# GpSimd's breaks between fours of indirect transfers wait for three landings instead of four

## The chip, the cores and the metric

The kernel runs on one core of a Trainium2 chip. The metric is the device time of one execution in microseconds; the time of a kernel is the median of several executions.

## The reference

Two layers on 128 graphs of 128 nodes with 128 features each (16,384 tokens), all in float32.

```python
x = x + gnn(layernorm(x), adj)       # agg = eps*x + adj @ x; h = silu(rmsnorm(agg @ W1 + b1)); h @ W2 + b2
x = x + ffn(layernorm(x))

def ffn(x):                          # 16 experts, each token uses 2
    gate_logits = x @ gate_w + gate_b
    topk_vals, topk_idx = jax.lax.top_k(gate_logits, 2)
    topk_w = jax.nn.softmax(topk_vals, axis=-1)
    h = jax.nn.relu(jnp.einsum('bsh,ehf->bsef', x, w1) + b1)      # 128 -> 256
    expert_out = jnp.einsum('bsef,efh->bseh', h, w2) + b2         # 256 -> 128
    sel = jnp.take_along_axis(expert_out, topk_idx[:, :, :, None], axis=2)
    y = x + jnp.sum(topk_w[..., None] * sel, axis=2)
    return layernorm(y) * gamma + beta
```

## The kernel before, in words

The tokens are worked on in 32 groups of four graphs (512 tokens). All engines run programs of their own that meet at semaphores; each program is written out step by step, and an engine takes its instructions in that order.

**Groups (to about 460 us).** For each group SyncE loads x and adj. TensorE, VectorE and ScalarE do the graph layer, the second layernorm and the choice of two experts for each token. ScalarE writes the normalised rows twice into `rows`, a ring of three groups (L769): it may overwrite group g − 3 only when that group's scatters have landed (L765). VectorE's `offset` (L1017) has to be there as well. VectorE works out the slot of each token in a list of its expert (`slot_i`, L1102). GpSimd then scatters the group's rows into `dispatched` in HBM, eight indirect transfers of 128 rows (L491 to L497): four, a wait until all four have landed, four more. There is no wait for landings between two groups; GpSimd waits for the next group's slots (L488) and weights (L489).

**Tiles (about 440 to 906 us).** The lists are cut into 143 tiles of 256 rows of one expert. SyncE's `tile_step` (L395) reads a tile's place from a table in SBUF (L374), stores the result of an earlier tile into `results` (L392) and issues the loads of rows (L385) and weights (L387) four tiles ahead, in a ring of six. TensorE transposes (L654) and multiplies (L665, L675, L680), ScalarE applies the relu (L825), VectorE evicts with the weight and the skip (L1243, two instructions a tile, `t_out` counts the tiles). Before it evicts a tile, VectorE waits for the landing of the store three tiles earlier (L1238). The first 12 tiles come from groups below 22, so SyncE waits only for the scatters of these (L411); later ones for all (L427). ScalarE reads eight addresses out of `pad_row` between tiles 6 and 7 (L837).

**Ways back.** GpSimd gathers for each group the two results of each of its 512 tokens from `results`, again eight indirect transfers of 128 rows (L505 to L520). Ahead of a group stand waits: for a count of evicted tiles at groups 0, 2, 4, 6, 9, 12, 15, 18, 21 and 24 (L507, the counts are worked out on the chip; group 24, `ALONE`, needs all tiles), for the rows' places (L509), for a free buffer in a ring of nine (L511), and, up to group 23, for the landing of all eight transfers of the group before (L513). Inside a group up to 23 GpSimd waits after four transfers for their landing (L517). From group 24 on there are no waits for landings. VectorE adds the two rows (`add_up`, L1294) when all eight have landed, and then VectorE and ScalarE do the last layernorm. From tile 49 on these steps are mixed with the tiles, a group for every four tiles, up to group 22; the rest follows behind the last tile. SyncE stores the groups (L439).

`ring_of(name, n)` makes n semaphores, `count(i, n, per)` a count inside or outside of a loop. Each landing adds 16 to its semaphore.

Of the kernel before, what the change touches and what calls it, by code (L numbers as in the profile page):

```python
# [6 lines left out]
GB = 4  # L7
NG = NB // GB
# [4 lines left out]
TOPK = 2  # L13
# [7 lines left out]
RING = 3  # L21
# [5 lines left out]
EARLY_AT = 22  # L27
# [8 lines left out]
RINGM = 9  # L36
# [2 lines left out]
PLACES_AT = (EARLY, 44, 52, 64, 76, 88, 100)  # L39
ROOM_M = 6  # L40
BURST = 4
NQ = NS * E
WROW = F + FC
LN_EPS = 1e-5
# [3 lines left out]
def gnn_moe(nc, x, adj_t, eps, w1, b1, rms_w, w2, b2, gate_w, gate_b, w_exp, w2_exp, b2_exp, gamma, beta, out):  # L48
# [9 lines left out]
    with ctx:  # L58
# [3 lines left out]
        def sem(name):  # L62
            return ctx.enter_context(nc.semaphore(name))

        def ring_of(name, n):
            return [sem(f"{name}{k}") for k in range(n)]
# [46 lines left out]
        rows = sb("rows", [P, RING, GB, TOPK, ROW])  # L113
# [12 lines left out]
        place = sb("place", [P, NG, GB * TOPK], i32)  # L126
# [112 lines left out]
        slot_done = sem("slot_done")  # L239
        place_done = sem("place_done")  # L240
        scattered = ring_of("scattered", RING)
        tot_done = sem("tot_done")
        tab = sem("tab")
        cols_done = sem("cols_done")
# [29 lines left out]
        back_done = sem("back_done")  # L274
        over_done = sem("over_done")
        moe_in = ring_of("moe_in", RINGM)
        p_sum = sem("p_sum")
        p_bn = sem("p_bn")
        p_rs = sem("p_rs")
# [8 lines left out]
        def count(i, n, per=1, each=RING):  # L288
            return per * n if i is None else i * (per * each) + per * n
# [46 lines left out]
        def _(sp):  # L336
# [71 lines left out]
            sp.wait_ge(zeroed, NT * TILE // P // BLANK * 16)  # L408
            sp.wait_ge(first_done, 1)
            for k in range(RING):  # L410
                sp.wait_ge(scattered[k], 16 * GB * TOPK * len(range(k, EARLY_AT, RING)))  # L411
            for n in range(EARLY):
                if n >= RING2:
                    sp.wait_ge(t_out, n - RING2 + 1)
# [9 lines left out]
            def all_dispatched():  # L424
                sp.wait_ge(padded, 16 * (E + 1))
                for k in range(RING):
                    sp.wait_ge(scattered[k], 16 * GB * TOPK * len(range(k, NG, RING)))  # L427

            for n in range(EARLY, FIRST):
                tile_step(None, n - 4)  # L430
# [24 lines left out]
        def _(pool):  # L455
# [28 lines left out]
            def step(i, t):  # L484
                g = t - 3
                if has(i, g):
                    k = g % RING
                    pool.wait_ge(slot_done, count(i, g + 1))  # L488
                    pool.wait_ge(tanh_done, count(i, g + 1))  # L489
                    pool.nop(nofuse=True)  # L490
                    for n in range(GB * TOPK):  # L491
                        if n and n % BURST == 0:
                            pool.wait_ge(scattered[k], count(i, g // RING, 16 * GB * TOPK, 1) + 16 * n)
                            pool.nop(nofuse=True)
                        nc.gpsimd.indirect_dma_start(  # L495
                            dispatched, bass.IndirectOffsetOnAxis(slot_i[:, k, n:n + 1], 0),
                            rows[:, k, n // TOPK, n % TOPK, :], None).then_inc(scattered[k], 16)  # L497

            pipeline(pool, step, *P1)

# [4 lines left out]
            for g in range(NG):  # L505
                if g == 0 or g in SEGS or g == ALONE:
                    pool.wait_ge(t_out, needs[len([c for c in SEGS if c <= g or g == ALONE])])  # L507
                if g % PG == 0:
                    pool.wait_ge(place_done, g // PG + 1)  # L509
                if g >= RINGM:  # L510
                    pool.wait_ge(p_n, g - RINGM + 1)  # L511
                if 1 <= g < ALONE:
                    pool.wait_ge(moe_in[(g - 1) % RINGM], 16 * GB * TOPK * ((g - 1) // RINGM + 1))  # L513
                pool.nop(nofuse=True)
                for n in range(GB * TOPK):
                    if g < ALONE and n and n % BURST == 0:
                        pool.wait_ge(moe_in[g % RINGM], 16 * (GB * TOPK * (g // RINGM) + n))  # L517
                    nc.gpsimd.indirect_dma_start(  # L518
                        moe_of(g)[:, n // TOPK, n % TOPK, :], None, results,
                        bass.IndirectOffsetOnAxis(place[:, g, n:n + 1], 0)).then_inc(moe_in[g % RINGM], 16)  # L520

        @block.tensor
        def _(pe):
# [198 lines left out]
        def _(act):  # L722
# [11 lines left out]
            def step(i, t, ahead_of_ut=None):  # L734
                g = t + 3
# [4 lines left out]
                g = t - 2  # L740
# [18 lines left out]
                if has(i, g):  # L759

                    k = g % RING
                    if i is None and g == 0:
                        act.wait_ge(made2, N_MADE2)
                    if g >= RING:
                        act.wait_ge(scattered[k], count(i, g // RING, 16 * GB * TOPK, 1))  # L765
                    act.wait_ge(nb_done[1], count(i, g + 1))
                    act.nop(nofuse=True)
                    for j in range(GB):
                        last = nc.scalar.activation(  # L769
                            rows[:, k, j, :, 0:D],  # L770
                            xs[:, bass.ds(count(i, g, GB) + j, 1), :].broadcast_to([P, TOPK, D]),
                            ACT.Identity, bias=nb[:, 1, k, j:j + 1], scale=rs[:, 1, k, j:j + 1])
                    last.then_inc(u_done, 1)
# [108 lines left out]
        def _(dve):  # L882
# [407 lines left out]

            def add_up(g):
                both = moe_of(g)
                dve.wait_ge(moe_in[g % RINGM], 16 * GB * TOPK * (g // RINGM + 1))
                nc.vector.tensor_tensor(both[:, :, 0, :], both[:, :, 0, :], both[:, :, 1, :], ALU.add)\  # L1294
                    .then_inc(p_sum, 1)

# [78 lines left out]
```

## Time and profile before

| what | value |
|---|---|
| median of 3 runs | 989.32 us (985.61 to 994.15) |
| the profiled execution | 990.7 us, of which the span from first to last instruction 988.8 |
| TensorE | busy 779.5 us, 79% |
| VectorE | busy 596.8 us, 60% |
| ScalarE | busy 551.7 us, 56% |
| GpSimd | busy 505.4 us, 51% |
| DMA | 140.76 MB, mean 142 GB/s |

The engines stand as PE (TensorE), PEld (its weight loads), DVE (VectorE), ACT (ScalarE), POOL (GpSimd) and SP (SyncE); a q behind the name is the engine's sequencer or queue. Times are microseconds from the start of the span. In a timeline a row is: start, duration, engine, line, operation, what is written and read, how many, and in brackets the idle time of that engine just ahead with what ended it. A releaser is inferred from semaphores; "issue" says that the profile shows none, and "remote" or "another core or an unknown queue" that it could not be told. An indirect transfer's row is GpSimd's own work of issuing it; its landing has no row and is seen by the wait that it ends.

### The profile page before, as it was taken

The page shows a single profiled execution, that of the slowest core. Times are in us where ns is not written, and L with a number is a line of the kernel's source. Part 1 is how long each engine was busy: PE and PEld are TensorE (multiplying, and loading weights), DVE is VectorE, ACT ScalarE, POOL GpSimd, SP SyncE. Part 2 cuts the span into 40 slices and gives each one's busy share as a digit, 9 for nine tenths or more (in the row PEclk, how much of TensorE's full clock was granted, in tenths as well). Part 3 has the DMA queues.
Part 4 walks back from the last instruction along what each step waited for, and adds up shares of the span by engine and source line. Part 5 has one row for each costly group of instructions (what it writes and reads, how often), then busy time and mean ns, then how long its engine had stood idle before and what let it go on. Part 6 is the DMA issues. An engine that isn't in the chain of part 4 may idle for free.

```text
span 988.8 us, 15762 instructions
## 1 busy us (share of the span) xinstructions
PE 779.5 (79%) x3649; PEld 505.8 (51%) x3650; DVE 596.8 (60%) x2164; ACT 551.7 (56%) x1123; POOL 505.4 (51%) x539
## 2 busy tenths in 40 slices
PE   5999999999999979867679888888888888983000
PEld 3455555555455445435557665666666666663000
DVE  2677787777777767763645545556556655555233
ACT  2898899989888879762223222343444444443221
POOL 2016566656655646666201555545545545455774
PEclk9998999999999989996979999998899999997555
DMA  5444444443344311142555666667767667774222
GB/s 155 150 169 147 138 145 145 145 142 132 136 142 143 135 50 45 45 109 75 143 145 152 164 163 162 178 164 188 185 184 189 187 183 189 201 198 128 83 75 84
DMA packets 136676, 140.76 MB, mean 142 GB/s; under 512 B 18323, under 2 KB 112291, under 8 KB 136358
## 3 DMA queue, kind: packets, MB, share of 16 engines
q1 hardware_dynamic: 117750, 102.67, 35.5%
q0 software_dynamic: 16384, 34.11, 12.1%
q10 hardware_dynamic: 2480, 3.34, 1.1%
q14 instruction: 46, 0.38, 0.1%
q8 instruction: 16, 0.26, 0.1%
HBM read 74.57 MB, written 65.49 MB: 142 GB/s over the span
## 4 chain that ended last, share of the span: by engine, by line
PE 18%; SPq 15%; issue 11%; DVE 6%; POOL 6%; another core or an unknown queue 3%; ACT 2%; DMA 1%; DVEq 0%; POOLq 0%; ACTq 0%
PE bank L680 6%; PE bank L665 5%; SPq L374 4%; POOL work L518 4%; SPq L392 4%; SPq L385 3%; SPq L387 3%; POOL rows L518 2%; PE bank L559 2%; PE bank L544 2%; PE bank L654 1%; DVE tout L1243 1%; PE bank L675 1%; ACT hid L825 1%
## 5 line engine op out<-in xcount | busy, mean ns | idle before, releaser
L495 POOL DMA_INDIRECT dispatched<-rows,slot_i x256 | 247.8, 968 | 222.8 <-issue 156.4
L518 POOL DMA_INDIRECT work<-results,place x184 | 181.1, 984 | 195.5 <-issue 69.5
L825 ACT ACTIVATE hid<-bank,wts 128x256 f32<-128x256 f32 x286 | 119.2, 471 | 289.4 <-PE bank L665 162.4
L1243 DVE SCALAR_TENSOR_TENSOR tout<-bank,gate,tin 128x128 f32<-128x128 f32 x274 | 83.5, 346 | 170.7 <-PE bank L680 87.8
L665 PE MATMUL bank<-tut,wts 128*128 128x256 f32 x572 | 158.6, 402 | 19.7 <-DVE tut L1221 13.4
L680 PE MATMUL bank<-w_all,hid 128*128 x1144 | 171.6, 295 | 0.0
L680 PEld LDWEIGHTS bank<-w_all,hid 128*128 128x128 f32 x1144 | 143.8, 197 | 17.8 <-issue 1.3
L544 PE MATMUL bank<-agg,w_sb 128*128 128x512 f32 x256 | 127.5, 622 | 0.0
L559 PE MATMUL bank<-work,w_sb 128*128 128x512 f32 x256 | 117.5, 602 | 3.8 <-ACT work L810 2.7
L665 PEld LDWEIGHTS bank<-tut,wts 128*128 128x128 f32 x572 | 102.8, 200 | 34.3 <-DVE tut L1221 16.7
L518 POOL DMA_INDIRECT rows<-results,place x72 | 69.6, 967 | 55.1 <-issue 26.3
L1117 DVE SCALAR_TENSOR_TENSOR work<-bank,b_sb,rms_b 128x512 f32<-128x512 f32 x128 | 87.6, 741 | 7.9 <-PE bank L544 7.5
L654 PE MATMUL bank<-ident,tin 128*128 128x128 f32 x286 | 60.9, 297 | 35.9 <-DMA tin<-dispatched 27.4
L810 ACT ACTIVATE work<-work,rms_sb 128x512 f32<-128x512 f32 x128 | 84.6, 710 | 0.4
L559 PEld LDWEIGHTS bank<-work,w_sb 128*128 128x128 f32 x256 | 49.3, 194 | 68.1 <-issue 60.8
L769 ACT ACTIVATE rows<-xs,nb,rs 128x256 f32<-128x256 f32 x128 | 66.3, 590 | 29.7 <-issue 20.2
L1221 DVE COPY tut<-bank 128x256 f32<-128x256 f32 x143 | 59.5, 417 | 22.3 <-PE bank L654 16.1
L544 PEld LDWEIGHTS bank<-agg,w_sb 128*128 128x128 f32 x256 | 47.6, 196 | 47.8 <-issue 47.8
L654 PEld LDWEIGHTS bank<-ident,tin 128*128 128x128 f32 x286 | 33.5, 147 | 48.8 <-DMA tin<-dispatched 32.5
L786 ACT ACTIVATE xn<-xs,nb,rs 128x128 f32<-128x128 f32 x128 | 52.5, 484 | 4.8 <-DVE nb L1017 4.8
L1006 DVE BATCH_NORM_STATS2 bn<-xs 128x6 f32<-128x256 f32 x128 | 48.5, 421 | 9.2 <-DMA xs<-in_x 5.8
L675 PE MATMUL bank<-b2e,ones_b 3*128 x143 | 40.4, 282 | 13.3 <-ACT hid L825 13.3
(190 smaller groups left out, 1008.6 us busy)
## 6 DMA issues: line engine op xcount, KB each, us to landing
tin<-dispatched SPq DMA_DIRECT2D x143, 132.0 KB
wts<-in_w_exp SPq DMA_DIRECT2D x143, 129.0 KB
results<-tout SPq DMA_DIRECT2D x26, 704.0 KB
results<-tout SPq DMA_DIRECT2D x137, 128.0 KB
xs<-in_x SPq DMA_DIRECT2D x32, 256.0 KB
adj_sb<-in_adj_t SPq DMA_DIRECT2D x32, 256.0 KB
out<-agg SPq DMA_DIRECT2D x32, 256.0 KB
dispatched<-rows,slot_i POOLq DMA_INDIRECT x256
```

The source lines that it names most:

```text
L495: nc.gpsimd.indirect_dma_start(dispatched, bass.IndirectOffsetOnAxis(slot_i[:, k, n:n + 1], 0), rows[:, k, n // TOPK, n % TOPK, :], None). ...
L518: nc.gpsimd.indirect_dma_start(moe_of(g)[:, n // TOPK, n % TOPK, :], None, results, bass.IndirectOffsetOnAxis(place[:, g, n:n + 1], 0)).th ...
L544: nc.tensor.matmul(h_ps[c][:, :], w1_sb[:, c * P:(c + 1) * P], agg[:, t % RING], start=True, stop=True).then_inc(h_done, 1)
L559: last = nc.tensor.matmul(out_ps[:, :], w2_sb[:, c, :], work[:, g % RING, c, :], start=(c == 0), stop=(c == HC - 1))
L654: last = nc.tensor.transpose(tut_ps[n % 2][:, a * P:(a + 1) * P], tin[:, k, a, 0:D], ident[:])
L665: last = nc.tensor.matmul(hid_ps[n % 2][:, c * TILE:(c + 1) * TILE], wts[:, k, c * P:(c + 1) * P], tut[:, n % 2, :], start=True, stop=True)
L680: last = nc.tensor.matmul(exp_ps[n % 2][:, a * D:(a + 1) * D], hid[:, n % 2, c, a * P:(a + 1) * P], w2_all[:, c, bass.ds(e, D)], start=Fal ...
L769: last = nc.scalar.activation(rows[:, k, j, :, 0:D], xs[:, bass.ds(count(i, g, GB) + j, 1), :].broadcast_to([P, TOPK, D]), ACT.Identity, b ...
L810: nc.scalar.activation(z, z, ACT.Silu, scale=rms_sb[:, c:c + 1]).then_inc(s_done, 1)
L825: last = nc.scalar.activation(hid[:, n % 2, c, :], hid_ps[n % 2][:, c * TILE:(c + 1) * TILE], ACT.Relu, bias=wts[:, k, F + c:F + c + 1], s ...
L1117: nc.vector.scalar_tensor_tensor(out=work[:, k, c, :], in0=h_ps[c][:, :], scalar=b1_sb[:, c:c + 1], in1=rms_b[:, k], op0=ALU.add, op1=ALU. ...
L1243: last = nc.vector.scalar_tensor_tensor(out=into[:, k, a, :], in0=exp_ps[n % 2][:, a * D:(a + 1) * D], scalar=gate[:, n % 2, a:a + 1], in1 ...
```

## The change

Of each four transfers the first three still count on the old semaphore, the fourth on a new one (`scattered_end`, `moe_end`). GpSimd's waits, at the break inside a group and ahead of the next group of gathers, ask for the three. Whoever uses the buffers (ScalarE's rows, VectorE's addition, SyncE's loads of tiles) waits for both semaphores, so for all eight transfers as before.

```diff
+AWAITED = 6
...
+        scattered_end = ring_of("scattered_end", RING)
...
+        moe_end = ring_of("moe_end", RINGM)
...
             for k in range(RING):
-                sp.wait_ge(scattered[k], 16 * GB * TOPK * len(range(k, EARLY_AT, RING)))
+                sp.wait_ge(scattered[k], 16 * AWAITED * len(range(k, EARLY_AT, RING)))
+                sp.wait_ge(scattered_end[k], 16 * 2 * len(range(k, EARLY_AT, RING)))
...
                         if n and n % BURST == 0:
-                            pool.wait_ge(scattered[k], count(i, g // RING, 16 * GB * TOPK, 1) + 16 * n)
+                            pool.wait_ge(scattered[k], count(i, g // RING, 16 * AWAITED, 1) + 16 * (BURST - 1))
                             pool.nop(nofuse=True)
+                        landed = scattered_end[k] if n % BURST == BURST - 1 else scattered[k]
                         nc.gpsimd.indirect_dma_start(
                             dispatched, bass.IndirectOffsetOnAxis(slot_i[:, k, n:n + 1], 0),
-                            rows[:, k, n // TOPK, n % TOPK, :], None).then_inc(scattered[k], 16)
+                            rows[:, k, n // TOPK, n % TOPK, :], None).then_inc(landed, 16)
...
                 if 1 <= g < ALONE:
-                    pool.wait_ge(moe_in[(g - 1) % RINGM], 16 * GB * TOPK * ((g - 1) // RINGM + 1))
+                    pool.wait_ge(moe_in[(g - 1) % RINGM], 16 * AWAITED * ((g - 1) // RINGM + 1))
                 pool.nop(nofuse=True)
                 for n in range(GB * TOPK):
                     if g < ALONE and n and n % BURST == 0:
-                        pool.wait_ge(moe_in[g % RINGM], 16 * (GB * TOPK * (g // RINGM) + n))
+                        pool.wait_ge(moe_in[g % RINGM], 16 * (AWAITED * (g // RINGM) + BURST - 1))
+                    landed = (moe_end if n % BURST == BURST - 1 else moe_in)[g % RINGM]
                     nc.gpsimd.indirect_dma_start(
                         moe_of(g)[:, n // TOPK, n % TOPK, :], None, results,
-                        bass.IndirectOffsetOnAxis(place[:, g, n:n + 1], 0)).then_inc(moe_in[g % RINGM], 16)
+                        bass.IndirectOffsetOnAxis(place[:, g, n:n + 1], 0)).then_inc(landed, 16)
...
                     if g >= RING:
-                        act.wait_ge(scattered[k], count(i, g // RING, 16 * GB * TOPK, 1))
+                        act.wait_ge(scattered[k], count(i, g // RING, 16 * AWAITED, 1))
+                        act.wait_ge(scattered_end[k], count(i, g // RING, 16 * 2, 1))
...
-                dve.wait_ge(moe_in[g % RINGM], 16 * GB * TOPK * (g // RINGM + 1))
+                dve.wait_ge(moe_in[g % RINGM], 16 * AWAITED * (g // RINGM + 1))
+                dve.wait_ge(moe_end[g % RINGM], 16 * 2 * (g // RINGM + 1))
```

SyncE's wait for all scatters (L427) gets the same second wait.

## Rows read from the trace of the kernel before

**Rows 1.** The page: the chain that ended last, shares of the span by engine

```profile
PE 18%; SPq 15%; issue 11%; DVE 6%; POOL 6%; another core or an unknown queue 3%; ACT 2%; DMA 1%; DVEq 0%; POOLq 0%; ACTq 0%
```

**Rows 2.** GpSimd's groups: busy us, mean ns of one | idle before, by releaser

```profile
L495 POOL DMA_INDIRECT dispatched<-rows,slot_i x256 | 247.8, 968 | 222.8 <-issue 156.4 <-DMA dispatched<-rows,slot_i 58.3 <-ACT rows L800 6.6
L518 POOL DMA_INDIRECT work<-results,place x184 | 181.1, 984 | 195.5 <-issue 69.5 <-DVE tout L1243 64.6 <-DMA work<-results,place 52.9
L518 POOL DMA_INDIRECT rows<-results,place x72 | 69.6, 967 | 55.1 <-issue 26.3 <-DMA rows<-results,place 16.0 <-DVE tout L1243 6.8
```

**Rows 3.** GpSimd's timeline, scatters of group 17 and the first of 18

```profile
286.18 0.96 POOL L495 DMA_INDIRECT dispatched<-rows,slot_i  x1 [2.69 <-issue]
...
289.97 0.96 POOL L495 DMA_INDIRECT dispatched<-rows,slot_i  x1 [0.30 <-issue]
293.07 0.96 POOL L495 DMA_INDIRECT dispatched<-rows,slot_i  x1 [2.14 <-DMA dispatched<-rows,slot_i]
...
298.12 0.96 POOL L495 DMA_INDIRECT dispatched<-rows,slot_i  x1 [0.30 <-issue]
```

**Rows 4.** Timeline of all engines from 430 us: group 28's scatters, group 31's rows

```profile
430.37 0.96 POOL L495 DMA_INDIRECT dispatched<-rows,slot_i  x1 [0.30 <-issue]
...
441.14 0.96 POOL L495 DMA_INDIRECT dispatched<-rows,slot_i  x1 [0.31 <-issue]
...
441.69 0.15 DVE L1017 SCALAR_TENSOR_TENSOR nb<-bn,rs 128x4 f32<-128x4 f32 x1
...
444.07 2.07 ACT L769 ACTIVATE rows<-xs,nb,rs 128x256 f32<-128x256 f32 x4 [5.11 <-DMA dispatched<-rows,slot_i]
...
446.20 1.12 PE L593 MATMUL bank<-ident,rows 128*128 128x128 f32 x4 [4.14 <-issue]
```

**Rows 5.** GpSimd's timeline, gathers of groups 0, 1, 24 and the last one

```profile
536.32 0.98 POOL L518 DMA_INDIRECT work<-results,place  x1 [58.26 <-DVE tout L1243]
...
540.12 0.95 POOL L518 DMA_INDIRECT work<-results,place  x1 [0.30 <-issue]
543.07 0.94 POOL L518 DMA_INDIRECT work<-results,place  x1 [2.00 <-DMA work<-results,place]
...
550.79 0.95 POOL L518 DMA_INDIRECT work<-results,place  x1 [2.79 <-DMA work<-results,place]
...
896.83 0.94 POOL L518 DMA_INDIRECT rows<-results,place  x1 [6.81 <-DVE tout L1243]
...
978.45 0.94 POOL L518 DMA_INDIRECT work<-results,place  x1 [0.30 <-issue]
```

**Rows 6.** VectorE's timeline: the additions of groups 0, 22 and 31

```profile
622.00 0.68 DVE L1294 TENSOR_TENSOR work<-work 128x512 f32<-128x512 f32 x1
...
887.17 0.68 DVE L1294 TENSOR_TENSOR work<-work 128x512 f32<-128x512 f32 x1
...
980.98 0.69 DVE L1294 TENSOR_TENSOR work<-work 128x512 f32<-128x512 f32 x1 [4.29 <-DMA work<-results,place]
```

**Rows 7.** A stretch: its length, busy of PE, PEld, DVE, ACT, POOL, PEclk, DMA, GB/s

```profile
447.00:455.00 8.00, 6.46 (x25) 4.90 (x23) 1.24 (x5) 2.94 (x5) 4.70 (x6) 0.58 0.13 42
```

**Rows 8.** Stretches, evictions (L1243) alone: length, busy of DVE (count), PEclk, DMA, GB/s

```profile
516.00:534.00 18.00, 4.27 (x14) 1.00 0.55 139
536.00:622.00 86.00, 16.36 (x54) 1.00 0.63 163
622.00:890.00 268.00, 53.72 (x177) 0.97 0.69 186
```

**Rows 9.** SyncE's timeline: stores without gathers (four apart), and beside a four

```profile
521.14 0.40 SPq L392 DMA_DIRECT2D results<-tout  x1
...
529.21 0.40 SPq L392 DMA_DIRECT2D results<-tout  x1
...
552.98 0.40 SPq L392 DMA_DIRECT2D results<-tout  x1
...
556.68 0.40 SPq L392 DMA_DIRECT2D results<-tout  x1
```

More of the change, by code:

```diff
@@ L426, in all_dispatched @@
                 for k in range(RING):
-                    sp.wait_ge(scattered[k], 16 * GB * TOPK * len(range(k, NG, RING)))
+                    sp.wait_ge(scattered[k], 16 * AWAITED * len(range(k, NG, RING)))
+                    sp.wait_ge(scattered_end[k], 16 * 2 * len(range(k, NG, RING)))
             for n in range(EARLY, FIRST):
```

## The prediction

> **What bounds the kernel now.** I read the page first, then GpSimd's groups of instructions, then GpSimd's timeline through both of its stretches, then what its breaks make others wait for, and last the pace of the tiles. The reader is to see that GpSimd, which the change is about, sets the end in one stretch only, and that the change does not reach that stretch.
>
> The chain that ended last [rows 1] gives 18% to TensorE, 15% to SyncE's queue, 6% to GpSimd and 2% to ScalarE. GpSimd issues 512 indirect transfers: 256 scatters and 184 + 72 gathers, each 0.97 to 0.98 us of its time [rows 2]. Those rows also show what its breaks cost: its idle time that a landing of its own transfers ended is 58.3 us in the scatters and 52.9 + 16.0 us in the gathers. That is the most the edit can touch, and only where somebody waits for GpSimd.
>
> In the scatters (68 to 478 us) four issues go out 1.263 us apart ((289.97 − 286.18) / 3), then comes one break of 2.14 us, then the other four [rows 3]. A group so takes some 11.9 us. Its inputs come every 12 to 13 us, so it mostly waits for the next group: the 2.69 us ahead of 286.18 is such a wait, the 0.30 us ahead of 298.12 is a group for which the inputs were already there. Only in the last groups, which come faster, is GpSimd late: group 28 starts 0.30 us after group 27. Its last scatter is issued at 441.14 + 0.96 = 442.10 us and lands at about 444.0. ScalarE's rows of group 31 may not overwrite that buffer before, and wait 5.11 us for it, until 444.07. TensorE is idle 4.14 us behind them [rows 4]. This is the one place of the scatters where a break is paid for.
>
> In the gathers (536 to 979 us) the first 24 groups have two breaks each: 2.00 us inside a group and 2.79 us between two groups, with issues 1.267 us apart [rows 5]. A group takes 14.5 us (550.79 − 536.32). Nobody waits for them: VectorE adds group 0 at 622.00 us and group 22 at 887.17 with no idle time ahead, whereas the gathers of group 0 were over by about 550 [rows 5, 6]. Group 24 may not start before all tiles are out: GpSimd stands 6.81 us until VectorE's last needed eviction, and starts at 896.83. From there 64 gathers without a break run 1.296 us apart ((978.45 − 896.83) / 63), and the last addition, at 980.98, waits for the last one [rows 5, 6]. So the end is: the tiles, then 82.6 us of unbroken gathers, then 9.4 us. The tiles are therefore what counts between 536 and 896 us.
>
> **The change part by part.** *Each break.* The fourth transfer was issued one step after the third, so its landing comes about one step later. Waiting for the third ends the break 1.25 us earlier: 2.14 becomes 0.88 in the scatters, 2.00 becomes 0.73 and 2.79 about 1.52 in the gathers. GpSimd's stream gets shorter by 32 × 1.26 = 40 us in the scatters and by 47 × 1.26 = 59 us in the gathers.
>
> *The scatters.* Before group 27 GpSimd then waits that much longer for the next inputs: nothing. At the end the breaks of groups 27 and 28 fall in the time where GpSimd is late, so group 28 lands 2 × 1.26 = 2.5 us earlier, at 441.5 us. What is late next is VectorE's offset for group 31, at 441.69 + 0.15 = 441.84 us [rows 4]; the rows start at about 442.1 instead of 444.07. That is −2.0 us, and the whole chain behind it (rows, transposes, tiles, lists, and so the first gather and the last tile) moves with it. The bounds: 0 if something else turns up in these 2 us, and more than 2 if TensorE keeps its clock: it is granted 0.58 of full speed between 447 and 455 us, behind the idle time, with 6.46 us busy [rows 7]. At full speed (2.4 instead of 1.2 GHz) those would be 3.2 us shorter at most. Half the idle time stays, so I take −2.0.
>
> *The gathers of groups 0 to 23.* They end some 59 us earlier if nothing holds them. Where they catch up with the tiles, the waits for evictions ahead of a segment hold them, and at group 24 they wait for the last tile in any case: the 6.81 us become 6.81 + up to 59 us. So no gain comes directly. What is left is what gathers do to the tiles. Without gathers 7 tiles (14 evictions) come out in 18 us, 2.57 us each; beside them 27 in 86 us and 88.5 in 268 us, 3.07 us each over both [rows 8]. The 115.5 tiles beside gathers so lose 0.50 us each, 57.8 us, or 1.20 us for each of the 48 fours. SyncE shows where: it puts the loads and the store of a tile in order, and its stores are 2.69 us apart without gathers ((529.21 − 521.14) / 3), 3.70 us apart with a four between them (552.98 to 556.68, inside the four that began at 550.79) [rows 9].
>
> The sum depends on whether the 57.8 us go with the number of gathers, which stays, or with the time in which gathers run, which shrinks from 354 to 295 us, or grow when fours stand closer. Lower end: with time, −57.8 × 59 / 354 = −9.6 us. Upper end: the pace of a four (3.70) held through all 295 us: 80 tiles lose 1.13 us each, 90 us, so +32 us. I take the number of gathers, so 0 us: the loss in SyncE's rows stands inside the fours and not in the breaks, there are as many fours as before, and tiles behind the last gather (about 40 us, 15 tiles) run at the pace without.
> The Trainium skill ("DMA: Bandwidth & Descriptors", section "Queues, rings and completion order") has each DMA engine go round the queues that have work, a packet at a time. By that rule a gather takes its turns from the loads wherever it stands, and the sum is 0 if turns are all that it costs; but a load meets gathers more often when they are queued for more of each microsecond, which speaks against the change and is the first rival. That a tile is slower beside a four agrees with both; no row shows longer runs of gathers beside tiles.
>
> *The unbroken gathers of groups 24 to 31.* They have no breaks before or after: 82.6 us, unchanged.
>
> *Added waits.* ScalarE, VectorE and SyncE each wait for a second semaphore where they waited for one: 29 times ahead of the rows, 32 ahead of the additions, 6 in lists. Behind the wait on ScalarE stand the rows, o_t and xn of a step; behind VectorE's the tile evictions. No row shows such an instruction by itself; ScalarE's sequencer has under 0.5% of the chain, 4.9 us for all its waits [rows 1], and some ten of them a step are there already, so one more is worth 0 to +0.5 us. I take 0. The fourth transfer must still land before the buffer is used, in the same place, so nothing else becomes earlier.
>
> The sum against the profiled execution (990.7 us, span 988.8): −2.0 + 0 + 0 + 0, a span of 986.8. That execution lies 1.4 us above the median of 989.32. Against the median: **987.3 us**.
>
> **Rivals.** *Closer fours slow the tiles (slower).* Place: SyncE's issues between 536 and 890 us. Now a four has 2.0 to 2.8 us behind it in which SyncE gets on; then 0.7 to 1.5. If SyncE's delay of a four reaches over the break, it adds up with the next one's. It decides from 0.25 us more loss for each four (48 × 0.25 = 12 us, which the 2.0 us of the scatters no longer cover); my price is a quarter more of the loss, 0.30 us: +14.4 − 2.0, 1,001.7; with a half more, 0.60 us, it is 1,016. For it: SyncE's queue has 15% of the chain [rows 1], so it has little idle time to make up a delay with. Against it: the gathers are then ahead, and the waits for evictions make them slow down again.
>
> *The loss goes with time (faster).* Fewer microseconds of gathers, fewer of slow tiles: −9.6 − 2.0, about 977.7; with TensorE's clock kept as well 974.5. For it: the counts of evictions [rows 8] say only that tiles are slower while gathers run, not with what of them. Against it: the rows of SyncE tie the loss to issues.
>
> *The break doesn't get shorter.* If several transfers land together, the third's landing is no earlier than the fourth's, and the 2 us stay: 989.3. Against it: in the unbroken stretch one transfer follows the other every 1.30 us and the last addition comes 1.6 us after the last issue (980.98 − 979.39) [rows 5, 6], which speaks for one by one.
>
> **How the numbers follow.** Forecast (conserved loss) 0.57, closer fours slower 0.15, loss by time 0.18, breaks unchanged 0.10. What a measurement of this kernel tells from no change is about 1%, 9.9 us: faster is below 979.4, slower above 999.2. Most of the loss-by-time case is faster, with a little of the forecast's lower edge: 0.19. Nearly all of the closer-fours case is slower: 0.14. The rest, 0.67, lies within. The forecast's own range is 980 to 994 (the three times shown spread over 985.6 to 994.2, and the clock may give 3 more); for 8 in 10 it reaches down to the loss-by-time case with the clock kept, 975, and up to 998.
>
> **What would show it.** Right: breaks of 0.7 to 0.9 us inside a group and about 1.5 between; ScalarE's idle ahead of the rows of group 31 about 3 us instead of 5.11, ended by VectorE; the gathers of group 23 over by about 835 to 850 us; a wait of some 45 us ahead of group 24; evictions beside gathers about 3.2 us apart, behind them 2.5; 64 gathers 1.30 us apart at the end. Wrong: breaks still at 2 us; an idle VectorE ahead of an addition before 896 us; group 24 starting more than 10 us away from 895, which would say that the loss is not tied to the number of fours.

## The result, and the profile after

The changed kernel is slower by 5.8%: ratio 1.058, 95% interval 1.053 to 1.063; its median is 1,073.3 us over ten executions (1,042 to 1,094), that of the kernel before 991.1. The executions of the changed kernel lie up to 5% apart, so the interval rests on the quickest of them, and the profiled one (1,086.6 us, span 1,084.8) lies above: its lengths are read below for where the time sits, and the experiments give the sizes.

The breaks got shorter. The first fence has GpSimd's timeline of the changed kernel (start, length, idle time before and what ended it): one break of the scatters, then the gathers of groups 0, 23 and 24 and the last one.

```profile
307.55 0.96 POOL L501 DMA_INDIRECT dispatched<-rows,slot_i  x1 [0.30 <-issue]
309.33 1.04 POOL L501 DMA_INDIRECT dispatched<-rows,slot_i  x1 [0.83 <-issue]
...
580.93 0.98 POOL L525 DMA_INDIRECT work<-results,place  x1 [69.64 <-DVE tout L1251]
...
584.85 0.94 POOL L525 DMA_INDIRECT work<-results,place  x1 [0.30 <-issue]
586.43 0.94 POOL L525 DMA_INDIRECT work<-results,place  x1 [0.64 <-DMA work<-results,place]
...
592.44 1.33 POOL L525 DMA_INDIRECT work<-results,place  x1 [1.31 <-issue]
...
946.91 0.94 POOL L525 DMA_INDIRECT work<-results,place  x1 [0.30 <-issue]
992.45 0.94 POOL L525 DMA_INDIRECT rows<-results,place  x1 [44.59 <-DVE tout L1251]
...
1074.37 0.94 POOL L525 DMA_INDIRECT work<-results,place  x1 [0.30 <-issue]
```

Against [rows 3, 5]: 0.83 instead of 2.14 us, 0.64 and 1.31 instead of 2.00 and 2.79 (these are short ones: the median inside a group of gathers is 1.20 us). The wait of some 45 us ahead of group 24 is there too, but that it comes out so close is chance: group 23 is issued by 947.9 us, not by 835 to 850, and group 24 starts at 992.45 instead of 896.83. GpSimd is not early, the tiles are late. GpSimd's groups in the changed kernel say the same.

```profile
L501 POOL DMA_INDIRECT dispatched<-rows,slot_i x256 | 246.0, 961 | 257.9 <-issue 183.4 <-ACT rows L808 62.7 <-DMA dispatched<-rows,slot_i 11.7
L525 POOL DMA_INDIRECT work<-results,place x184 | 181.6, 987 | 210.4 <-DVE tout L1251 130.0 <-issue 60.5 <-DMA work<-results,place 19.9
L525 POOL DMA_INDIRECT rows<-results,place x72 | 70.7, 983 | 101.3 <-DVE tout L1251 70.1 <-issue 25.5 <-DMA rows<-results,place 5.6
```

Idle time ended by landings fell from 58.3, 52.9 and 16.0 us [rows 2] to 11.7, 19.9 and 5.6; idle time ended by evictions and rows took its place (62.7, 130.0, 70.1). In all GpSimd waits longer than before (569.6 instead of 473.4 us, the sums over the three groups), and mostly for the others. The evictions of the changed kernel in three stretches (length, VectorE's busy time with the count, granted clock, DMA share, GB/s) show the pace:

```profile
560.00:578.00 18.00, 4.27 (x14) 1.00 0.55 141
581.00:667.00 86.00, 13.22 (x44) 0.81 0.56 145
667.00:948.00 281.00, 47.69 (x157) 0.89 0.60 159
```

Without gathers 14 evictions in 18 us, as before. Beside them 44 in 86 us where there were 54, and 157 in 281 us where there were 177 in 268 [rows 8]: 3.65 us for a tile instead of 3.07. The granted clock is 0.81 and 0.89 instead of 1.00 and 0.97. All engines in the stretch from the first gather to group 24, first of the kernel before, then of the changed one (length, busy us of PE, PEld, DVE, ACT, POOL with counts, clock, DMA):

```profile
536.00:897.00 361.00, 308.51 (x1775) 229.41 (x1775) 204.10 (x651) 137.39 (x350) 187.55 (x193) 0.98 0.68 180
```

```profile
581.00:992.00 411.00, 333.37 (x1770) 253.10 (x1770) 201.62 (x649) 137.64 (x348) 188.64 (x192) 0.88 0.59 158
```

VectorE and ScalarE do the same work in the same time (204 and 202, 137 and 138 us). TensorE needs 25 us more for as many matmuls, at the lower clock, and is idle 25 us longer (78 instead of 52). Both halves of the 50 us are TensorE's. Who waits is in the table of waits (engine, line, what it waited for: us in total, times, longest), of the kernel before and then of the changed one; "remote" is a wait that the profile ends with no instruction of the core, and both lines wait for TensorE's semaphores:

```profile
DVE tout L1243 <- remote: 62.2, 20, 4.8
...
ACT hid L825 <- remote: 39.4, 10, 7.2
```

```profile
ACT hid L833 <- remote: 110.8, 26, 11.4
DVE tout L1251 <- remote: 84.1, 24, 6.5
```

By the profile, which models their ends, TensorE's matmuls are over long before these waits end. Eight matmuls and two evictions belong to each tile, so they can be counted off. Beside the gathers, a VectorE that has waited starts its eviction 0.3 us behind the end shown for the tile's last matmul in the median of the kernel before, and 2.6 us at most; in the changed kernel it is 0.1 us in the median, but over 2 us in 31 of 98 cases and up to 8.6. The chain that ended last has turned from SyncE to TensorE ([rows 1] had PE 18%, SPq 15%):

```profile
PE 43%; DVE 19%; issue 12%; another core or an unknown queue 11%; ACT 9%; SPq 3%; DVEq 1%; DMA 0%; ACTq 0%
```

When are the announcements made? The next table counts the updates of TensorE's semaphores in the trace (not all are recorded), 590 to 860 us, in updates per us: while GpSimd is in a run of issues 0.3 us apart, and in the break behind it, by the time since the last issue of the run ended. The last four lines are experiments, told further below.

```
                       in a run  0-0.5  0.5-1  1-1.5  1.5-2  2-3 us after   time spent at 1-1.5
kernel before             0.36    0.05   1.09   4.87   1.13   0.81           18 us
changed kernel            0.35    0.22   0.90   5.37   1.05   0.46           10 us
long pause (e7)           0.36    0.05   2.40   3.72   1.06   0.44           19 us
two awaited, pause (e9)   0.30    0.19   2.62   3.82   1.11   0.69           18 us
runs of eight (e11)       0.20    0.32   0.21   1.58   6.59   0.21            9 us
two awaited (e4)          0.21    0.22   0.95   1.00   0.25   2.50            4 us
```

The kernel before has it already: inside a run of four TensorE gets few results out, and a flood comes 1.0 to 1.5 us behind the last issue. Its break of 2 us and more reaches past the flood; one of 0.6 to 1.3 us often ends ahead of it, and then the next run begins with TensorE still held (10 instead of 18 us in that column). The flood is also well ahead of the landing of the fourth transfer, which ends the break at 2.25 us in the median: TensorE's results get out while a transfer is still on its way. The scatters show the same between 100 and 440 us: 0.54 updates per us inside a run of the kernel before and 0.46 of the changed one, 1.9 and 3.4 in the half microsecond from 1.0 us on. That became the theory, called *release* below, from e6 on; e1 to e4 were run under an earlier one, *overlap*, by which TensorE loses time wherever GpSimd issues while the last of the four before is still on its way.

### The profile page after: what moved, and what is told of

Same layout as the page of the kernel before. It is cut to its first block, busy times and chain, and to the rows that moved or that the text cites. A ratio compares the mean times of both kernels' runs of the same rounds, so it can differ in the third digit from the quotient of the medians.

```text
span 1084.8 us, 15826 instructions
## 1 busy us (share of the span) xinstructions
PE 828.7 (76%) x3649; PEld 543.5 (50%) x3650; DVE 596.8 (55%) x2164; ACT 553.1 (51%) x1123; POOL 505.2 (47%) x539
## 4 chain that ended last, share of the span: by engine, by line
PE 43%; DVE 19%; issue 12%; another core or an unknown queue 11%; ACT 9%; SPq 3%; DVEq 1%; DMA 0%; ACTq 0%
PE bank L687 12%; PE bank L672 10%; PE bank L566 6%; PE bank L551 5%; DVE work L1125 3%; ACT work L818 2%; PE bank L661 2%; PE bank L623 2%; PE bank L682 2%; DVE bn L1014 2%; DVE tout L1251 2%; PE bank L637 2%; DVE prod L1131 1%; DVE tut L1229 1%
## 5 line engine op out<-in xcount | busy, mean ns | idle before, releaser
L672 PE MATMUL bank<-tut,wts 128*128 128x256 f32 x572 | 176.5, 438 | 74.3 <-DVE tut L1229 51.0
L687 PE MATMUL bank<-w_all,hid 128*128 x1144 | 188.6, 315 | 0.0
L687 PEld LDWEIGHTS bank<-w_all,hid 128*128 128x128 f32 x1144 | 159.1, 215 | 19.7 <-issue 5.6
L672 PEld LDWEIGHTS bank<-tut,wts 128*128 128x128 f32 x572 | 112.8, 219 | 94.1 <-DVE tut L1229 56.4
L551 PE MATMUL bank<-agg,w_sb 128*128 128x512 f32 x256 | 133.3, 646 | 0.0
L566 PE MATMUL bank<-work,w_sb 128*128 128x512 f32 x256 | 120.9, 616 | 4.6 <-ACT work L818 2.8
L525 POOL DMA_INDIRECT rows<-results,place x72 | 70.7, 983 | 101.3 <-DVE tout L1251 70.1
L637 PEld LDWEIGHTS bank<-gw_sb,ut 128*128 128x128 f32 x256 | 39.7, 225 | 25.7 <-issue 15.1
```

What stands on the lines that cost most here:

```text
L525: nc.gpsimd.indirect_dma_start(moe_of(g)[:, n // TOPK, n % TOPK, :], None, results, bass.IndirectOffsetOnAxis(place[:, g, n:n + 1], 0)).th ...
L551: nc.tensor.matmul(h_ps[c][:, :], w1_sb[:, c * P:(c + 1) * P], agg[:, t % RING], start=True, stop=True).then_inc(h_done, 1)
L566: last = nc.tensor.matmul(out_ps[:, :], w2_sb[:, c, :], work[:, g % RING, c, :], start=(c == 0), stop=(c == HC - 1))
L672: last = nc.tensor.matmul(hid_ps[n % 2][:, c * TILE:(c + 1) * TILE], wts[:, k, c * P:(c + 1) * P], tut[:, n % 2, :], start=True, stop=True)
L687: last = nc.tensor.matmul(exp_ps[n % 2][:, a * D:(a + 1) * D], hid[:, n % 2, c, a * P:(a + 1) * P], w2_all[:, c, bass.ds(e, D)], start=Fal ...
```

## The experiments

The sums of all runs. The breaks are medians of the time from the end of a fourth issue to the next issue, a pause or a wait for evictions included (scatters | gathers, inside a group / between groups); "first tile" is the start of the first eviction, "stretch" the time from the first gather to group 24, all from the profiled execution. Each ratio stands beside runs of the kernel before on the same chip.

```
run                        ratio to before [95%]     breaks             first tile  stretch
kernel before              1                         2.11 | 2.25/2.90     454.2      360.5
changed kernel             1.058 [1.053, 1.063]      0.85 | 1.20/1.49     494.4      411.5
e1 scatters only           1.017 [1.010, 1.024]      0.84 | 2.80/2.84     461.9      366.2
e2 gathers only            1.021 [1.015, 1.028]      2.09 | 1.14/1.76     453.6      380.2
e3 full wait               1.009 [1.006, 1.011]      2.10 | 2.90/2.95     450.3      369.9
e4 two awaited             1.170 [1.161, 1.180]      0.30 | 0.30/5.44     489.1      478.9
e5 changed again           1.031 [1.025, 1.038]      0.83 | 1.20/1.66     460.0      389.6
e6 short pause             1.002 [0.998, 1.005]      1.18 | 1.35/2.11     459.2      354.9
e7 long pause              0.985 [0.978, 0.991]      1.47 | 1.71/2.34     451.8      344.0
e8 small gathers           1.110 [1.105, 1.116]      0.83 | 0.73/1.30     452.8      459.4
e9 two awaited, pause      0.986 [0.978, 0.993]      1.94 | 1.43/1.93     449.0      342.4
e10 longer pause           0.990 [0.983, 0.996]      1.80 | 1.97/2.53     449.4      342.0
e11 runs of eight          1.130 [1.122, 1.137]      0.30 | 0.30/2.38     501.3      432.5
e12 before again           one run, 988.4 us         2.11 | 2.37/2.97     452.7      359.0
e13 full wait again        one run, 992.7 us         2.08 | 2.82/2.96     448.1      368.0
```

**e1 to e4: which stage, the semaphores, the dose.** e3 adds to the changed kernel, at all three breaks, the wait for the fourth; e1 adds it in the gathers alone (the last two lines), e2 in the scatters alone (the first):

```diff
+pool.wait_ge(scattered_end[k], count(i, g // RING, 16 * 2, 1) + 16)
+pool.wait_ge(moe_end[(g - 1) % RINGM], 16 * 2 * ((g - 1) // RINGM + 1))
+pool.wait_ge(moe_end[g % RINGM], 16 * (2 * (g // RINGM) + 1))
```

> Only the scatters' breaks are short; the gathers wait for all four again. In the profile of the changed kernel the first eviction of the tiles came at 495 us instead of 455 (+40), and group 24 of the gathers began 411.5 us after the first gather instead of 360.5 (+51). Overlap theory (TensorE loses time wherever GpSimd issues a transfer while the last of the four before it is still on its way): each stage pays for its own breaks, so about 989 + 40 = 1,029 us here, first eviction near 495, the gathers' stretch near 360. Rival, gathers alone (the scatters' loss is an accident of that execution): 989 +- 6. Rival, semaphores and added waits: they are all still here, so near 1,073.

> Only the gathers' breaks are short; the scatters wait for all four again. Overlap theory: 989 + 51 = 1,040 us, first eviction near 455, the gathers' stretch to group 24 near 410. Rival, scatters alone: 989 +- 6. Rival, semaphores and added waits: near 1,073 whichever break is short.

> The second semaphores and the added waits of the users stay; GpSimd waits at every break for both semaphores, so for all four transfers, as in the kernel before. Overlap theory: 989 +- 6 us, breaks of 2.1 us in the scatters again. Semaphore theory (two semaphores for each group, five added waits on SyncE, ScalarE, VectorE and two on GpSimd cost the time): 1,060 or more.

e4 leaves two of each four on their own semaphore:

```diff
-AWAITED = 6
+AWAITED = 4
-landed = scattered_end[k] if n % BURST == BURST - 1 else scattered[k]
+landed = scattered_end[k] if n % BURST >= BURST // 2 else scattered[k]
...
```

> GpSimd waits at each break for the first two of four, so up to two may still be in flight; nothing else differs from the changed kernel. Overlap theory: breaks of under 0.5 us and still less time in which no transfer is in flight, so slower again than the changed kernel, 1,080 to 1,120 us. Rival, an effect of exactly one late transfer or of the place of the break: 1,073 +- 15. Rival, the loss goes with the length of time GpSimd is at work: faster than the changed kernel, 1,040 to 1,060.

Both stages lose: 1,006.7 and 1,010.7 us, less each than the profile of the changed kernel had let expect (1,029 and 1,040). The semaphores and waits by themselves are not the cause (995.2). The gathers' loss is clear. That of the scatters is weaker: e1 is 0.82% above e3, about as much as the two intervals leave open, though its first tile is 11.6 us later. The dose is: with breaks of 0.3 us 1,151 us, above the 1,080 to 1,120 that was expected. In e4 GpSimd at times issues for 15 us and more without a break, and its timeline of all engines shows what that does:

```profile
700.90 0.84 ACT L833 ACTIVATE hid<-bank,wts 128x256 f32<-128x256 f32 x2 [8.51 <-PE bank L672]
...
701.87 0.39 PE L682 MATMUL bank<-b2e,ones_b 3*128 x1 [2.43 <-issue]
...
702.19 2.08 PE L687 MATMUL bank<-w_all,hid 128*128 x8
...
704.06 0.63 PE L661 MATMUL bank<-ident,tin 128*128 128x128 f32 x2
704.57 0.95 POOL L525 DMA_INDIRECT rows<-results,place  x1 [0.30 <-issue]
...
715.81 0.94 POOL L525 DMA_INDIRECT rows<-results,place  x1 [0.30 <-issue]
717.69 0.61 DVE L1251 SCALAR_TENSOR_TENSOR tout<-bank,gate,tin 128x128 f32<-128x128 f32 x2 [19.39 <-remote]
...
720.45 0.42 DVE L1229 COPY tut<-bank 128x256 f32<-128x256 f32 x1 [2.15 <-remote]
...
720.57 0.84 ACT L833 ACTIVATE hid<-bank,wts 128x256 f32<-128x256 f32 x2 [17.22 <-remote]
...
720.93 2.08 PE L672 MATMUL bank<-tut,wts 128*128 128x256 f32 x4 [16.24 <-DVE tut L1229]
...
721.08 0.61 DVE L1251 SCALAR_TENSOR_TENSOR tout<-bank,gate,tin 128x128 f32<-128x128 f32 x2
```

GpSimd has issued without a break since 687.96. The eight matmuls in the fence are shown as over at 704.27; counted off, they belong to the eviction at 721.08, and the eviction at 717.69 waits for the eight of the tile before, shown as over at 694.34, which is 23.3 us earlier. It starts 0.94 us after GpSimd's last issue ends (715.81 + 0.94), and 0.08 us after an update of the semaphore of those matmuls (717.61); the last recorded update of the store that it has to wait for too is at 690.8. From 704.69 to 717.69 the profile shows no work of the core but the issuing of gathers. The other way nothing is held: ScalarE ends at 701.74, in the middle of the run, and TensorE's next instruction, which needs it, starts at 701.87. And at 720.45 VectorE takes one tile's transposes, and 0.12 us later ScalarE takes four products that TensorE works out behind them and that take 1.16 us by the profile: here at least the work had been done earlier and its results were late. The clock granted behind it is the lower one of the two levels (1.2 GHz): 0.50 from 717 to 724 us, after 16.24 us in which the profile shows TensorE idle.

```profile
717.00:721.00 4.00, 0.07 (x1) 0.07 (x1) 1.11 (x4) 0.43 (x2) 0.00 (x0) 0.50 0.35 83
721.00:724.00 3.00, 3.00 (x8) 1.95 (x9) 2.81 (x7) 1.25 (x4) 0.00 (x0) 0.50 0.46 116
```

**e5: the changed kernel again,** unedited, on the chip of the next three.

> The changed kernel as it is, beside the next three on the same chip. With only one stage's breaks short the times were 1,007 (scatters) and 1,011 us (gathers), against 995 with full waits. If the stages only add, 995 + 12 + 16 = 1,023 us here; if each makes the other worse, or the first measurement's 1,073 holds on this chip too, 1,042 to 1,093.

1,018.4 us: the stages add, within the intervals (0.82%, e1 against e3, and 2.14%, e2 against the kernel before, make 2.96%; measured 3.13%). e2 stands against the kernel before because its gathers, like those of the changed kernel, do not wait for the pair of semaphores. That this is not the 5.8% of the first measurement is not explained; the first tile was 40 us late there and 6 here, with the same scatter code.

**e6, e7, e10: the break by a clock of its own.** GpSimd waits for three as in the change and then fills a spare tile, whose size sets the pause (150, 500, 900 elements: 0.2, 0.52, 0.85 us):

```diff
 pool.wait_ge(moe_in[g % RINGM], 16 * (AWAITED * (g // RINGM) + BURST - 1))
+nc.gpsimd.memset(spare[:], 0.0).then_inc(paused, 1)
+pool.wait_ge(paused, pauses)
...
```

> The changed kernel with a memset of 150 elements on GpSimd (about 0.22 us and its own semaphore) at each break behind the wait for three: breaks of about 1.2 us in the scatters and 1.5 in the gathers instead of 0.85 and 1.2. Release theory (TensorE's completions are held while GpSimd issues back to back and come in a flood 1.0 to 1.5 us after the last issue of a run, in the kernel before and after alike; a break that ends ahead of that point releases nothing): part of the loss comes back, 1,000 to 1,045 us. Rival, landing (the next four must not start before the fourth has landed, 2.1 us): like the changed kernel, or slower by the pauses. Rival, rate (the loss goes with the number of issues per us): 5% of the loss at most.

> As the run with the short pause, with a memset of 500 elements (0.52 us and its semaphore): breaks of about 1.5 us in the scatters and 1.85 in the gathers, past the flood at 1.0 to 1.5 us and still ahead of the landing at 2.1 to 2.9. Release theory: nearly all of the loss comes back, 990 to 1,005 us, and the flood ahead of the next issue is seen again in nearly all breaks. Rival, landing: within 2% of the changed kernel on this chip. Rival, rate: a quarter to a half of the loss.

> As the run with the long pause (970 us, breaks of 1.5 and 1.7), with a memset of 900 elements: breaks of about 1.85 us in the scatters and 2.1 in the gathers, near those of the kernel before (2.1 and 2.25). Release theory with GpSimd's own time against it (some 110 breaks, 0.35 us each, partly hidden): 965 to 985 us, towards the kernel before. Rival, the second semaphore or the memset itself helps: 970 or under, the longer the better.

A pause of 0.2 us took back nearly all of the loss (988.4 us), one of 0.52 us more than all of it (970.2): better than release was priced, and far from the landing theory, since the fourth transfer is on its way in all three and the break of e7 ends well ahead of the 2.1 us at which four have landed. e7's rows (two fours, the pause between them) and its stretch:

```profile
598.67 0.94 POOL L538 DMA_INDIRECT work<-results,place  x1 [0.30 <-issue]
...
600.62 0.84 ACT L846 ACTIVATE hid<-bank,wts 128x256 f32<-128x256 f32 x2 [2.80 <-PE bank L700]
600.68 0.52 POOL L527 MEMSET spare<- 128x500 f32 x1 [1.07 <-DMA work<-results,place]
...
601.97 0.95 POOL L538 DMA_INDIRECT work<-results,place  x1 [0.77 <-POOL spare L527]
```

```profile
534.00:877.00 343.00, 299.15 (x1767) 224.90 (x1765) 203.16 (x648) 136.32 (x347) 216.67 (x239) 1.00 0.70 190
```

The last issue ends at 599.61; ScalarE gets TensorE's result at 600.62, 1.01 us later, and the next run begins at 601.97. The clock is 1.00 all the way, and the same matmuls take 299 us. e10 is no better than e7: its gathers end at 872.7 and group 24 starts 0.3 us later, so there GpSimd's own time has become the bound, as it has in e3 and in one execution of the kernel before (e12: group 23 ends at 893.9, group 24 starts at 894.2). Its forecast counted some 110 breaks; there are 79.

**e8: an eighth of the bytes.** The gathers fetch 16 of 128 columns, from the input x (the sums behind them are of other numbers).

```diff
-moe_of(g)[:, n // TOPK, n % TOPK, :], None, results,
+moe_of(g)[:, n // TOPK, n % TOPK, 0:16], None, x.rearrange("p n (e c) -> (p n e) c", c=16),
```

> The changed kernel whose gathers fetch 16 of a row's 128 columns, from the input x instead of the results (the sums behind them are made of other numbers; counts of transfers, descriptors and issues are the same, an eighth of the bytes). If TensorE is held by the bytes of the gathers or the memory behind them, the stretch from the first gather to group 24 falls from the changed kernel's length by most of its loss (30 us or more of the 51) and the completions in a run of issues come evenly. If it is held by the issuing itself or by the number of descriptors in flight, that stretch and the flood stay as they are, within 15 us.

Neither came true: the stretch grew to 459.4 us. Smaller transfers land earlier, so the wait for three ends earlier: breaks of 0.73 instead of 1.20 us inside a group. So fewer bytes do not free TensorE. The break is shorter here as well, so what bytes alone would do is not shown; the loss goes with the shorter break, again.

**e9: two awaited, with a pause.** e4 with a memset of 1,250 elements at each break.

> The kernel that waits for two of four (1,151 us, breaks of 0.3 us), with a memset of 1,250 elements (about 1.15 us and its semaphore) at each break: breaks of about 1.6 us, with two transfers still on their way when the next four are issued. Release theory (the length of the break alone decides, whatever has landed): back to the level of the run with the long pause, 965 to 990 us. Rival, landing (transfers of two fours that overlap cost the time): 1,100 or more, since the same transfers overlap in number.

968.5 us against 1,151 without the pause. Fewer transfers are on their way than without it, since the third lands during the pause (the changed kernel's break, 1.20 us, ends with the third landing). The fourth still is: four have landed only 2.25 us behind the last issue in the kernel before, and the break inside a group is 1.43 here. So one transfer is left over in the changed kernel, e7 and e9 alike, and only the length of the break differs. This decides against landing and for release. A milder form, by which the loss goes with the time that two fours overlap, is not excluded by these runs; what speaks against it is the flood, which comes while the fourth is still on its way. GpSimd's rows in e9, a break between groups and one inside:

```profile
594.11 0.94 POOL L538 DMA_INDIRECT work<-results,place  x1 [0.30 <-issue]
595.06 1.16 POOL L527 MEMSET spare<- 128x1250 bf16 x1
596.99 0.95 POOL L538 DMA_INDIRECT work<-results,place  x1 [0.77 <-POOL spare L527]
...
601.08 0.94 POOL L538 DMA_INDIRECT work<-results,place  x1 [0.30 <-issue]
602.02 1.15 POOL L534 MEMSET spare<- 128x1250 bf16 x1
603.45 0.95 POOL L538 DMA_INDIRECT work<-results,place  x1 [0.27 <-POOL spare L534]
```

**e11: longer runs.** The kernel before with one line changed, so with the full wait and no second semaphore:

```diff
-BURST = 4
+BURST = 8
```

> The kernel before with eight transfers in a row in place of four and four: no break inside a group, the full wait between the groups of the gathers (2.8 us). Release theory: a run of eight holds TensorE's completions for 10 us instead of 5, which is more than its rings cover, so slower than the kernel before in spite of half the breaks, 1,030 us or more. Rival, break time (what counts is the share of time that GpSimd pauses, or the number of issues): within 3% of the changed kernel, or faster, since GpSimd saves 2.1 us per group.

1,108.9 us, though a break of 2.4 us stands behind every eight gathers: the length of a run counts too, and none of the change's edits is needed for the loss. The flood comes 1.5 to 2 us behind a run of eight. Its scatters are in runs of eight too, and the first tile is 47 us late.

**e12, e13: what the second semaphore costs.** The kernel before and e3, unedited, on one chip.

> The kernel before, for its trace beside the next run on the same chip. Its gather breaks were 2.25 us inside a group and 2.9 between groups in the median in the first profile. Theory A (the second semaphore makes the landing of four known later, which lengthens the gathers' breaks): the same 2.25 and 2.9 here, and group 23 over some 12 us earlier than in the next run. Theory B (the length of the breaks differs from chip to chip): the same breaks in both runs.

> The kernel with both semaphores awaited, as in the third experiment (0.85% slower than the kernel before, gather breaks of 2.9 us inside a group and 2.95 between). Theory A: 2.9 us inside a group again, against 2.25 in the kernel before beside it; the other breaks and the scatters alike in both. Theory B: as the kernel before beside it, within 0.1 us.

Theory A: inside a group of gathers the break is 2.82 us with two semaphores and 2.37 with one, 0.45 us more in 24 places, 11 us; between groups (2.96 and 2.97) and in the scatters (2.08 and 2.11) there is no difference. The stretch is 9 us longer. In both runs group 24 starts 0.3 us behind group 23, so GpSimd's breaks count in full. Each is one execution, and why the wait is longer only there stays open.

## Why the prediction was wrong

987.3 us were forecast with a range of 975 to 998; the ratio of 1.058 makes 1,047 us of 989.3.

*What held.* The breaks are shorter, in the median by 1.26 us in the scatters, 1.05 inside a group of gathers (0.2 less than forecast) and 1.41 between groups. ScalarE's wait ahead of group 31's rows is ended by VectorE, no longer by a landing, though it is 5.71 us and not 3, as VectorE is late:

```profile
481.75 2.07 ACT L777 ACTIVATE rows<-xs,nb,rs 128x256 f32<-128x256 f32 x4 [5.71 <-DVE nb L1025]
```

Tiles without gathers keep their 2.57 us; the unbroken gathers did not change (1,074.37 − 992.45 is 81.9 us, [rows 5] 81.6).

*The step that failed: the gathers of groups 0 to 23, set to 0.* The loss of tiles beside gathers was tied to the number of fours, because SyncE's rows are slow inside fours [rows 9]. Those rows were the trail of TensorE being held: SyncE's stores wait for VectorE, VectorE for TensorE. The loss goes with the length of a run of issues and with whether the break behind it reaches past the flood. With 48 fours as before it grew from 57.8 us by 51 us in the profiled execution and by 31 in e5 (389.6 against e12's 359.0). The prediction's own sign of this being wrong came true: group 24 started at 992.45 us (938.7 in e5), over 10 us from 895. The upper bound of +32 us rested on the pace of a single four in the kernel before, which is a four with a full break behind it. That it nearly fits e5 is luck, as it was reckoned for 295 us of gathers; and the range, which ends at 998, held only a third of it.

*The scatters, −2.0.* The landing no longer ends ScalarE's wait, but the wait did not get shorter, so nothing was gained there; and the hold is there as well, where no loss had been priced: the first tile was 40 us late in the profiled execution, 6 to 8 us in e5 and e1, and not late in e8, with the same scatters; why it differs so stays open. The same holds for the sentence that the breaks ahead of group 27 cost nothing.

*Added waits, 0 to +0.5.* Of the users' waits nothing was seen. The 0.85% of e3 belong to GpSimd's waiting for both semaphores in the gathers, which the changed kernel does not do.

*The rivals.* "Closer fours slow the tiles" had the sign, and its condition, a delay that reaches over the break, is what happens. Its place was wrong: SyncE's queue lost its part of the chain, from 15% to 3%. Its price, 0.30 to 0.60 us per four, was too low: 31 / 48 is 0.64 in e5, 51 / 48 is 1.06 in the profile. What spoke against it, that waits for evictions slow the gathers down again, did not make up for it: GpSimd's waits for evictions grew to 130.0 and 70.1 us, and the stretch by 51. "The loss goes with time" may hold once the breaks are long enough: in e7 and e9 the gathers are over sooner, and the stretch is 16 and 18 us shorter than before. But the clock is kept there as well (0.98 before, 1.00 in e7), and the two were not taken apart. It also shows that "nobody waits for the gathers" holds only just: with 6.81 us to spare in the profiled execution, with none in e12. "The break doesn't get shorter" is out by the first fence.

*The rule behind the forecast.* The prediction weighed the Trainium skill's "DMA: Bandwidth & Descriptors" (section "Queues, rings and completion order"): DMA engines take turns between queues, a packet at a time, so that a gather would cost turns wherever it stands. The loss does not go that way: with the same transfers the stretch was 411.5 and 389.6 us without a pause and 344.0 with one (e7).

*Open.* Whether TensorE itself ever stands still in a run or only its announcements do: its ends are modelled. The results taken 0.12 us apart in e4 speak for the announcements, but in that one place alone. Which resource links it to GpSimd's issuing. And why the loss differs so much between measurements of one kernel (3.1 and 5.8%).

## What to carry to other kernels

A wait can do more than it says: this one waited for landings and, by its 2 us, also gave TensorE the time to get its results out. Before a break is shortened, look at who makes progress in it (count semaphore updates by the time since the break began), not only at who waits for its end. Where GpSimd issues indirect transfers beside TensorE's work, runs of four with breaks of 1.4 to 2.0 us were best here (e7, e9 and e10, which their intervals do not tell apart). A small memset lengthens a break without waiting for the last transfer to land, and gave 1.5% over the kernel before (0.985, 0.978 to 0.991).

## What the runs showed of the hardware

While GpSimd issues indirect transfers 0.3 us apart, TensorE's results reach the other engines at 0.2 to 0.4 updates per us, and at 3.7 to 5.4 per us in the half microsecond that begins 1.0 us behind the last of four issues, where the break is long enough to see it; behind eight it is from 1.5 us on. What goes the other way is not held: where TensorE stood idle for the others inside a run, it started 0.05 to 0.15 us behind VectorE's copy and 0.13 to 0.27 us behind ScalarE's relu (in the kernel before, the changed one, e4 and e11), as outside of runs. Nor is VectorE's hand-over to ScalarE: among the unbroken gathers of the kernel before, ScalarE starts at 930.55 us on what VectorE ended at 930.52.

The Trainium skill ("SBUF — State Buffer", section "SBUF: two separate sides") says that TensorE and ScalarE never wait for another engine's port and that no DMA is slowed by compute or the other way round. ScalarE's part agrees: it hands on within 0.27 us inside a run. TensorE is slowed in these runs all the same: the same matmuls took 299 to 333 us, and idle gaps of 16 us opened, by how GpSimd spaced its issues (e7, the changed kernel, e4). Whether a port is the path no run shows, so this is no case against the sentence.

The granted clock follows: 0.98 before, 0.88 changed, 0.79 in e4 and 1.00 in e7, for the stretch beside the gathers. About half of the changed kernel's loss there (25 of 50 us) is TensorE's work at the lower level, behind the idle time, and not the idle time itself.
